# Block 0 of a feed-forward stack in split products, the state row by column groups, and a new order of the work around them

**Profile.** One profiled execution on the slowest core, in us unless ns is written; L12 is line 12 of the kernel. 1 busy time (PEld: TensorE's weight loads), 2 busy tenths in 40 slices (PEclk: granted clock), 3 DMA queues, 4 the chain that ended last, 5 costly groups with the idle time before them and its releaser, 6 DMA issues.

```text
span 108.9 us, 1983 instructions; the slowest of 8 cores (107.7 to 108.9 us)
## 1 busy us (share of the span) xinstructions
PE 101.6 (93%) x634; PEld 88.0 (81%) x634; DVE 79.2 (73%) x279; ACT 66.6 (61%) x175; POOL 44.2 (41%) x113
## 2 busy tenths in 40 slices
PE   6999969999999999999999999997988999999890
PEld 6999858887787678888798897965767999999790
DVE  0388925897976699769588995897867779777351
ACT  4102032989960655988898788467478788787700
POOL 6524077788885334140331432243271440342200
PEclk9999999999889999999999999999999999999999
DMA  1999999999800000000000000000000000000112
GB/s 27 191 334 338 287 276 301 285 326 298 292 6 0 0 0 3 6 0 3 0 0 0 6 0 0 0 0 0 0 0 6 0 0 0 0 3 6 48 48 96
DMA packets 3998, 8.68 MB, mean 80 GB/s; under 512 B 586, under 2 KB 1108, under 8 KB 3732
## 3 DMA queue, kind: packets, MB, share of 16 engines
q1 hardware_dynamic: 3988, 8.56, 26.2%
HBM read 8.03 MB, written 0.52 MB: 79 GB/s over the span
## 4 chain that ended last, share of the span: by engine, by line
PE 72%; DVE 10%; ACT 10%; POOL 4%; issue 1%; POOLq 0%; DVEq 0%
PE XA L614 7%; PE T L642 7%; PE T L543 6%; PE BB L568 5%; PE A L347 5%; PE BB L572 4%; PE A L359 4%; PE T L347 3%; ACT NRM L721 3%; DVE X L1274 3%; PE A L463 2%; ACT SQ L791 2%; POOL rstd L911 2%; PE XA L347 2%; PE XA L359 2%; PE A L354 2%
## 5 line engine op out<-in xcount | busy, mean ns | idle before, releaser
L917 POOL TENSOR_TENSOR rstd<-ss,mhalf 128x1 f32<-128x1 f32 x24 | 14.9, 632 | 30.5 <-ACT SQ L791 30.5
L911 POOL TENSOR_TENSOR rstd<-ve,mhalf 128x1 f32<-128x1 f32 x16 | 9.2, 586 | 18.7 <-ACT NRM L721 14.0
L814 ACT ACTIVATE G<-T,vec,gam 128x256 f32<-128x256 f32 x24 | 12.2, 561 | 4.2 <-PE T L543 4.2
L721 ACT ACTIVATE NRM<-X,sbias 128x256 f32<-128x256 f32 x12 | 6.1, 507 | 7.5 <-DVE sbias L1030 7.3
L543 PE MATMUL T<-ident,NRM 128*128 128x128 f32 x48 | 9.4, 295 | 1.0 <-ACT NRM L799 0.7
L1017 DVE CAST GH<-G 128x256 fp32r<-128x256 f32 x20 | 5.9, 293 | 5.1 <-ACT G L814 4.8
L543 PEld LDWEIGHTS T<-ident,NRM 128*128 128x128 f32 x48 | 5.0, 140 | 4.4 <-ACT NRM L799 3.8
L642 PE MATMUL T<-SQ 128*128 128x128 f32 x40 | 7.4, 372 | 1.0 <-DVE SQ L1318 1.0
L614 PE MATMUL XA<-CT,BN 128*128 128x256 f32 x32 | 8.2, 408 | 0.0
L642 PEld LDWEIGHTS T<-SQ 128*128 128x128 f32 x40 | 7.2, 284 | 1.0 <-DVE SQ L1318 1.0
L568 PE MATMUL BB<-GH,W 128*128 128x256 f32 x48 | 7.7, 281 | 0.0
(11 more groups left out here) (261 smaller groups left out, 288.3 us busy)
## 6 DMA issues: line engine op xcount, KB each, us to landing
QI<-q SPq DMA_DIRECT2D x6, 256.0 KB, 15.3
WF<-scales SPq DMA_DIRECT2D x6, 256.0 KB, 15.8
BN<-lru_b SPq DMA_DIRECT2D x1, 1024.0 KB, 10.6
CT<-lru_c SPq DMA_DIRECT2D x1, 1024.0 KB, 14.0
X<-x SPq DMA_DIRECT2D x2, 256.0 KB, 4.8
WFOLD<-w_fold SPq DMA_DIRECT2D x1, 512.0 KB, 6.0
WGATE<-w_gates SPq DMA_DIRECT2D x1, 512.0 KB, 6.9
WP<-w_p SPq DMA_DIRECT2D x2, 256.0 KB, 7.4
```

The source lines that it names most:

```text
L721: act.activation(NRM[:, t], X[:, t], ACT.Square, scale=1.0 / math.sqrt(D), bias=sbias[:, t:t + 1], accum_out=ve[:, t:t + 1]).then_inc(ln_v ...
L814: act.activation(G[j][:, c], T[:, c, 0:PT], ACT.Gelu, scale=gam[:, b, c:c + 1], bias=col(V_BET + b, c)).then_inc(g_done, 1)
L911: pool.tensor_tensor(rstd[:, t:t + 1], ve[:, t:t + 1], mhalf[:], ALU.pow).then_inc(ln_rstd, 1)
L917: pool.tensor_tensor(rstd[:, t:t + 1], ss[:, t:t + 1], mhalf[:], ALU.pow).then_inc(ff_rstd, 1)
```

**Starting point.**

| | before |
|---|---|
| time, median of 2 runs | 112.4 us (112.37 to 112.44) |
| profiled execution, its own time | 110.92 us |
| its span, slowest core (all: 107.7 to 108.9) | 108.9 us |
| TensorE busy | 101.6 us, 93% |
| TensorE weight loads busy | 88.0 us |
| VectorE busy | 79.2 us, 73% |
| ScalarE busy | 66.6 us, 61% |
| GpSimd busy | 44.2 us, 41% |
| chain that ended last: TensorE, VectorE, ScalarE, GpSimd | 72%, 10%, 10%, 4% |

**Computes.**

```python
x = x + rglru_mixer(_layernorm(x))   # projections, relu conv fold, gates, scan over 512 tokens, projection
x = x + _L0_ffn_ref(_layernorm(x), ...)
x = x + _L0_attn_b_ref(_layernorm(x), ...)
x = x + _L0_ffn_ref(_layernorm(x), ...)

# _L0_ffn_ref, six 256x256 weights w = (q / 7.5 - 1) * scale + lora_b @ lora_a
for blk in range(3):
    y = _qlora_linear(h, *weights(2 * blk))
    y = _layernorm(y, ln_gamma[blk], ln_beta[blk])
    y = jax.nn.gelu(y, approximate=False)
    y = _qlora_linear(y, *weights(2 * blk + 1))
    h = y + h

# _L0_attn_b_ref
xn_re = lam_re * x_re - lam_im * x_im + gammas * Bu_re
xn_im = lam_re * x_im + lam_im * x_re + gammas * Bu_im
y = 2.0 * (xn_re @ C_re.T - xn_im @ C_im.T) + u_in @ D.T
```

**Change tried.**

- The small vectors come in one transfer with the two matrices of the convolution fold, and weight 1 is loaded ahead of the bias rows. Fifteen warm-up products are made in place of twenty, and the first transpositions stand ahead of the fold. VectorE takes the statistics of the first pair before it waits for the vectors.
- ScalarE makes the decay of a pair before the second tanh of that pair.
- Block 0 of the first use of the stack takes the split products; the parts of weights 0 and 1 are made before it, and its input and its gelu are split as in the other blocks. Weight 0 is centred while it is split.
- The state row is made by eight products, whose stationary operand is 128x32 with one column in use, each written into one of four groups of 32 rows; ScalarE copies the sum, and the broadcast follows after the second piece of the recurrent unit's fold. VectorE's eight steps go.
- On VectorE, updates of `x` and their small operations stand ahead of work on weights and of the split of gelu; ScalarE has a matching order, with the halves of weights 2 to 5 at other places.

Its core (waits, banks and repeats cut):

```diff
@@ -79,9 +79,9 @@
 LN1, LN2, LN3, LN4 = range(4)
 NUPDATE = 4
 COPIED = (3, 2, 4, 5)
-CENTRED_LATE = (2, 4)
+CENTRED_LATE = (0, 2, 4)
 CHAIN = (5, 0, 6, 0, 0, 0)
-WARM_UP = 20
+WARM_UP = 15
 
 
...
 
         W = sb("W", [P, NW, 2, KC, D], F32R)
-        WFOLD = sb("WFOLD", [P, 2, KC, D])
+        FOLDVEC = sb("FOLDVEC", [P, 2 * KC * D + VW])
+        WFOLD = FOLDVEC[:, 0:2 * KC * D].rearrange("p (a k d) -> p a k d", a=2, k=KC)
+        vec = FOLDVEC[:, 2 * KC * D:]
         WP1 = sb("WP1", [P, KC, D])
         WC = sb("WC", [P, KC, D])
...
@@ -324,11 +324,12 @@
                 sy.dma_start(WF[i][:], sc_d[i]).then_inc(ld_sc[i], 16)
 
             ff_weight(0)
+            ff_weight(1)
             sy.wait_ge(rows_zero, 1)
             sy.dma_start(rows[0:NROW - 1], rows_d).then_inc(ld["rows"], 16)
             sy.dma_start(rows[LOW_ROW:LOW_ROW + NROW - 1], rows_d).then_inc(ld["rows"], 16)
             sy.dma_start(CT[:], c_d).then_inc(ld["c"], 16)
-            for i in range(1, NLIN):
+            for i in range(2, NLIN):
                 ff_weight(i)
             sy.dma_start(WD[:], dd_d).then_inc(ld["d"], 16)
             for t in range(NT):
...
-                if (use, b, j) == (0, 0, 0):
-                    pe.wait_ge(wf_done, 1)
-                elif j == 0 and (use == 0 or b == 0):
+                if use == 0 and j == 0:
                     pe.wait_ge(wf_hi, parts_of_weight(2 * b))
                     pe.wait_ge(wf_lo, parts_of_weight(2 * b))
                 if (use, b, j) == (0, 0, 1):
                     between()
                 for i in range(TPP):
                     ffa_row(use, b, j, i)
-                if (use, b) == (0, 0):
-                    for i in range(TPP):
-                        for k in range(KC):
-                            pe.wait_ge(n_hi, ln + KC * j + k + 1)
-                            ins = pe.matmul(out[i], H[j][:, k, i * P:(i + 1) * P], WF[0][:, k, :], start=False, stop=(k == KC - 1))
-                        ins.then_inc(a_mm, 1)
-                    return
-
                 def high_share(i, k):
...
@@ -616,12 +594,21 @@
                 if (c, half) == (KC - 1, 1):
                     ins.then_inc(lru_fold, 1)
 
+            def state_columns():
+
+                pe.wait_ge(state_done, 1)
+                pe.wait_ge(wf_done, 1)
+                for n in range(2 * SC):
+                    g = n % (P // RANK)
+                    ins = pe.matmul(XB[g * RANK:(g + 1) * RANK, 0, :], st[:, n, :], CT[:, n // SC, n % SC, :],
+                                    start=(n < P // RANK), stop=(n >= P // RANK), skip_group_check=True)
+                ins.then_inc(state_mm, 1)
+
             def state_row():
 
-                pe.wait_ge(x_done, NT + TPP)
                 pe.wait_ge(state_sum, 1)
                 pe.wait_ge(id_zero, 3)
-                pe.matmul(B[1][0:2 * LOW_ROW, 0:D], ones[:], st_out[:], start=True, stop=True).then_inc(lrow_mm, 1)
+                pe.matmul(XB[0:2 * LOW_ROW, 1, :], ones[:], st_out[:], start=True, stop=True).then_inc(lrow_mm, 1)
 
             def lru(t):
                 if t == 0:
...
@@ -660,8 +649,10 @@
             project3(0)
             lora(range(NLO, NLIN))
             project3(1)
+            state_columns()
             turn_norm(LN2, 0)
             fold_lru(1, 0)
+            state_row()
 
             def last_layer(use):
...
@@ -782,6 +773,11 @@
                     return
                 high(W_FF0 + i, WF[i][:], wf_hi)
 
+            def lru_row_high():
+                act.wait_ge(lrow_mm, 1)
+                act.wait_ge(id_zero, 3)
+                act.activation(lrow[0:2 * LOW_ROW], XB[0:2 * LOW_ROW, 1, :], ACT.Identity).then_inc(lrow_high, 1)
+
             def ff_squares(use, b, j):
 
...
@@ -814,19 +810,20 @@
                     act.activation(G[j][:, c], T[:, c, 0:PT], ACT.Gelu, scale=gam[:, b, c:c + 1],
                                    bias=col(V_BET + b, c)).then_inc(g_done, 1)
 
+            norm_copy(LN1, 0)
             act.wait_ge(fold_mm, KC)
             act.activation(WC[:], flat3(B[0]), ACT.Identity).then_inc(conv_copied, 1)
+            conv_out(0)
             norm_copy(LN1, 1)
-            conv_out(0)
+            gate_tanh_a(0)
             conv_out(1)
             act.wait_ge(logs_done, 1)
             act.activation(small[:, M_LMOD], logs[:, Z_NU], ACT.Exp, scale=-1.0).then_inc(lmod, 1)
-            gate_tanh_a(0)
+            decay(0)
             gate_tanh_x(0)
-            decay(0)
             gate_tanh_a(1)
+            decay(1)
             gate_tanh_x(1)
-            decay(1)
             for j in range(NPAIR):
                 input_weight(j)
             act.wait_ge(gam_ready, 1)
...
@@ -837,9 +834,15 @@
             ln_squares(LN2, 0)
             for i in COPIED[2:]:
                 lora_copy(i)
+            weight_high(0)
+            weight_high(1)
+            act.wait_ge(state_mm, 1)
+            act.activation(st_out[:], XB[:, 0, :], ACT.Identity).then_inc(state_sum, 1)
             for c in range(KC):
                 h_start_high(LN2, 0, c)
+            lru_row_high()
             ln_squares(LN2, 1)
+            weight_high(2)
             act.wait_ge(bias_sum, 1)
 
             def ffn_layers(use):
...
@@ -1117,17 +1122,6 @@
                 dve.tensor_scalar(bfac[:, 1], logs[:, Z_GL], -2.0, None, ALU.mult).then_inc(bfac_ready, 1)
                 dve.tensor_copy(th_hi[:], logs[:, Z_TH]).then_inc(logs_done, 1)
 
-            def state_rows():
-
-                dve.wait_ge(ld["c"], 16)
-                dve.wait_ge(state_done, 1)
-                yield from lts(st_out[:], CT[:, 0, 0], st[:, 0, 0:1])
-                parts = [(h, k) for h in range(2) for k in range(SC)]
-                for h, k in parts[1:-1]:
-                    yield from lstt(st_out[:], CT[:, h, k], st[:, h, k:k + 1], st_out[:], ALU.mult, ALU.add)
-                dve.scalar_tensor_tensor(out=st_out[:], in0=CT[:, 1, SC - 1], scalar=st[:, 1, SC - 1:SC], in1=st_out[:], op0=ALU.mult,
-                                         op1=ALU.add).then_inc(state_sum, 1)
-
             def bias_rows():
 
...
@@ -1182,15 +1176,7 @@
                     if c < KC - 1:
                         step(ins)
                 then(ins)
-                if i:
-                    dve.tensor_scalar(wsum[:, i], wsum[:, i], -1.0 / D, None, ALU.mult).then_inc(wf_done, 1)
-                    return
-                then(dve.tensor_scalar(wsum[:, i], wsum[:, i], -1.0 / D, None, ALU.mult))
-                for c in range(KC):
-                    ins = dve.tensor_scalar(w[:, c], w[:, c], wsum[:, i, c:c + 1], None, ALU.add)
-                    if c < KC - 1:
-                        step(ins)
-                ins.then_inc(wf_done, 1)
+                dve.tensor_scalar(wsum[:, i], wsum[:, i], -1.0 / D, None, ALU.mult).then_inc(wf_done, 1)
 
             def weight_low(i):
                 dve.wait_ge(wf_hi, parts_of_weight(i))
...
             def gelu_parts(use, b, j):
 
-                if (use, b) == (0, 0):
-                    return
                 n = gn(use, b, j)
+                if (use, b, j) == (0, NBLK - 1, 1):
+                    ln_norms(LN3, 0, (0,))
+                    residual(use, 1)
                 for c in range(KC):
                     dve.wait_ge(g_done, KC * (NPAIR * ffn(use, b) + j) + c + 1)
                     high(GH[j][:, c], G[j][:, c], g_hi)
...
@@ -1316,45 +1299,45 @@
 
 
             dve.memset(SQ[:, 0, 0:P], 0.0).then_inc(warm_set, 1)
+            dve.memset(st[:], 0.0).then_inc(st_zero, 1)
             dve.memset(quarter[:], 0.25)
             dve.memset(root_eps[:], math.sqrt(EPS))
-            dve.wait_ge(ld["vec"], 16)
+            ln_stats(LN1, 0)
+            ln_norms(LN1, 0)
+            dve.wait_ge(ld["fold"], 16)
             dve.tensor_scalar(gam[:], vec[:, V_GAM * KC:(V_GAM + NBLK) * KC].rearrange("p (v c) -> p v c", c=KC),
                               math.sqrt(D), None, ALU.mult).then_inc(gam_ready, 1)
             link(dve.tensor_scalar(hb[:], vec[:, V_BA * KC:(V_BX + 1) * KC].rearrange("p (v c) -> p v c", c=KC), 0.5, None,
                                    ALU.mult))
             dve.tensor_tensor(b13[:], vec[:, V_B1 * KC:(V_B1 + 1) * KC], vec[:, V_B3 * KC:(V_B3 + 1) * KC], ALU.add).then_inc(bias_sum, 1)
-            for _ in range(7):
+            beside(exp_chain, 4)
+            ln_stats(LN1, 1)
+            for _ in range(3):
                 beside(exp_chain, 1)
                 beside(decay_chain, 1)
-            ln_stats(LN1, 0)
-            beside(exp_chain, 2)
-            ln_norms(LN1, 0)
-            ln_stats(LN1, 1)
-            beside(exp_chain, 2)
-            for t in tiles(0):
-                dve.wait_ge(ln_turn, t + 1)
-                dve.tensor_copy(H[0][:, :, t * P:(t + 1) * P], norm_bank(LN1, t)).then_inc(n_hi, 1)
             ln_norms(LN1, 1)
             dve.wait_ge(bconv_mm, 1)
```

(116 more changed lines are left out.)

56 lines of the change are left out of this document (29 added, 27 removed).

**Forecast.** The prediction took TensorE to bound the kernel through most of its span. Its terms, 1.2 + 0.6 - 0.5 + 1.7 = 3.0 us won, took 112.4 to 109.4 us, range 107.0 to 111.9.

**After the run.** Change in run time: +1.2%.

| | before | after |
|---|---|---|
| time, median | 112.21 us (10 runs, 110.40 to 112.73) | 111.97 us (11 runs, 111.27 to 112.20) |
| first comparison, after / before | | 1.0122 (1.0085 to 1.0159) |
| both on another chip, clock full in all cores | 111.03 us | 111.39 us, ratio 1.0027 (0.9998 to 1.0057) |
| profiled execution, its own time; its span | 110.92; 108.9 us | 110.56; 108.8 us |
| TensorE, VectorE, ScalarE, GpSimd busy | 101.6, 79.2, 66.6, 44.2 us | 99.8, 79.7, 68.0, 45.6 us |

The first ratio can't be read without the clock: it sets the quickest runs of before, at 110.4 us, against runs after in every one of which two or more cores show a mean granted clock near 0.974. At full clock on one chip the change makes no difference that can be measured; the two profiled executions, 110.92 and 110.56 us, lie 0.3% apart.

The account below looks back on a forecast made before the run.

Parts of the forecast that it names:

- I count 1.2 us won: At the start: five fewer warm-up products and TensorE's 0.99 us idle for the convolution's output, partly held back; 1.2 us won.
- 0.5 lost: State row: eight more f32 products on TensorE, overlapping in four column groups, 1.0 us, half in a norm wait; 0.5 lost.
- 0.6 won: Block 0: sixteen products become split, about 1.1 us less, but VectorE must make splits earlier; 0.6 us won.
- 1.7 won: Last stretch, 64 to 80 us: state step, weight part and broadcast leave the chain, updates come earlier; 1.7 us won.
- The named way to no gain: Column groups don't overlap (3.4 us in a row) and weight parts delay block 0 by about 1 us, giving 112.8 us.

**Why the prediction was wrong.**

**The main cause, which the sum didn't have: GpSimd's chain of small operations.** GpSimd makes sine, cosine and state for the state row in one dependent chain, and only then the rstd of the second norm (the factor by which VectorE normalises). Before, core 4 ended the chain at 35.22 us and had the rstd at 36.27; VectorE used it at 36.67, behind an update of `x` that waited for TensorE's last projection of the mixer (its end: 36.95), so GpSimd showed in no wait. The change makes TensorE end that projection at 35.86 us and GpSimd end the chain at 36.72. Both the norm and the new state products then wait for it, and TensorE and VectorE idle together. With four of the chain's seven polynomial rounds left out, at full clock, the changed kernel went from 1.0027 to 0.9907 of the kernel before, that is 1.3 us, and block 0's first row, which had followed the chain by 4.62 or 4.63 us in every core, followed the projection by 3.82 or 3.83 us. The same cut in the kernel before changed nothing (0.9994, though at a lower clock).

**Why the chain came late.** In core 4 it started at 14.84 us in place of 13.82 and took 21.9 us in place of 21.4, so it ended 1.5 us later. It starts after VectorE's small operations on the vectors. Before, the vectors had a transfer of their own and were in use at 3.79 us in this core; now they come with the fold's matrices and are in use at 8.01. The change gives VectorE a new order at the start too; which of the two delays the chain was not tried apart. The prediction counted on the fold's load and VectorE's small operations as a brake on TensorE's start, and did not ask what else waits for them. An estimate from these rows: with the chain still ending at 35.22 us the row would have come 4.63 us later, at 39.85, and by the projection alone at 35.86 + 3.83 = 39.69. So of GpSimd's 1.66 us in this core (5.49 in place of 3.83) 1.5 us would be its own delay, and hardly any of it TensorE's earlier start.

**"I count 1.2 us won" at the start: the size was right, the worth was not.** The first gate product came 1.09 us earlier in core 4 and 1.38 in the mean of the eight. But the row hung on GpSimd: with five warm-up products put back the first gate product came 0.45 us later and the ratio was 1.0020 against 1.0027.

**"0.5 lost" for the state row: mis-sized by a factor of three.** Column groups do overlap: the sixteen instructions of eight f32 products take 1.00 us (35.41 to 36.41 with the chain cut), not 3.4. The Trainium skill's page "TensorEngine Tiling (Array Packing)", section "Tiling Modes", states that a 128x32 tiling gives four tiles that can work in parallel; the trace agrees, with 1.00 us. But none of it was hidden in a wait, and the broadcast added 0.58 us (38.73 to 39.31) between the fold and block 0, which the prediction had counted only as a gain where it was taken away. From the projection to the row it was 3.8 us with the row's work and 2.3 without, 1.5 us. Without the row's work 0.7 of these 1.5 us is lost again behind the first row (24.57 us to the last layer in place of 23.86), where ScalarE waits for VectorE's work on the weights. The row on VectorE had cost the kernel before 0.6 us (ratio 0.9947 without it).

**"0.6 won" in block 0: 0.08 us.** From the first row to the last layer core 4 took 23.96 us before and 23.88 after. Before, the chain that ended last stays on TensorE from that row to the squares of block 1's first pair, which begin 10.75 us after it (39.57 to 50.32). After, the products are shorter (1.43 us for the four of the first tiles, 41.69 to 43.12, in place of 1.73), but the chain leaves TensorE at the broadcast and passes through ScalarE, which splits the state row (0.38 us), takes the squares of the second norm (0.98) and makes half a part of weight 2 (0.49) before it squares block 0's first pair; the squares of block 1's first pair begin 10.60 us after the row (41.35 to 51.95). That this order on ScalarE is what took the gain was read from the chain and not tried.

**"1.7 won" in the last stretch: 1.1 us.** The mechanism held: 0.30 us before and 0.81 us behind the recurrent unit's first product, with the state steps and the weight parts out of the chain. That is a third less than forecast, and what took the rest was not tried.

**The named way to no gain** (groups that don't overlap, weight parts ahead of the norm that delay block 0 by 1 us) was not the one that came true: the groups overlap, and without state row and with a short chain the first row follows the projection by 2.3 us, no later than before. The work on weights showed only behind that row, by 0.7 us, and only in the kernels without the state row.

The sum with the measured terms, for core 4 at full clock: 1.09 + 0.08 + 0.30 + 0.81 won, 2.87 given back between projection and block 0, 0.59 us lost. Of the 2.87, 1.2 us is left with the chain cut (3.83 in place of 2.62) and 1.66 us is GpSimd's. In the mean of the eight cores 0.06 us is won where 3.0 were forecast: 1.26 us went to GpSimd, 0.70 to the state row beyond the 0.5 counted, 0.54 in block 0 and 0.64 in the last stretch, and the start brought 0.2 more than counted.

**What to carry to other kernels.**

Slack of an engine off the chain is a number of its own: before TensorE is moved forward by a microsecond, read for each consumer of another engine how long its result had been ready, here 0.40 us for the rstd of the second norm, and whether the same change delays that engine, here by 1.5 us. A merged load can be early for one reader and late for another, as here, where the vectors were in use at 8.01 us in place of 3.79, so follow every reader of both parts. Work given to the engine that bounds a stretch should stand where that engine waits, and its place has to be found in the trace after the other parts of the change, not in the one before.

**What the hardware showed.**

**The granted clock.** On one chip it fell to 0.81 of full speed, a value between the two levels (1.2 and 2.4 GHz), in all cores of the four kernels profiled on it (GpSimd's chain cut before and after the change, and the changed kernel without the state row, with the chain whole and cut), once in each core, and came back by itself. With GpSimd's chain cut in both, the windows of core 0, first the kernel before (stretch, its length, busy us and instructions of TensorE, its weight loads, VectorE, ScalarE and GpSimd, then granted clock, DMA share, GB/s):

```profile
12.00:20.00 8.00, 7.01 (x35) 5.98 (x35) 4.63 (x31) 2.15 (x7) 4.52 (x17) 1.00 0.99 295
20.00:28.00 8.00, 8.00 (x43) 6.72 (x45) 6.79 (x17) 7.22 (x14) 6.51 (x19) 0.97 1.03 328
28.00:36.00 8.00, 8.00 (x44) 6.27 (x38) 5.67 (x15) 3.99 (x8) 2.14 (x6) 0.81 0.11 40
36.00:44.00 8.00, 8.00 (x40) 6.27 (x37) 6.46 (x29) 4.14 (x14) 2.33 (x4) 0.87 0.00 0
```

and then the changed kernel:

```profile
12.00:20.00 8.00, 7.52 (x37) 6.47 (x36) 6.35 (x40) 4.13 (x11) 4.06 (x12) 1.00 1.01 317
20.00:28.00 8.00, 8.00 (x37) 6.53 (x40) 7.24 (x17) 5.75 (x10) 6.58 (x18) 0.82 0.96 325
28.00:36.00 8.00, 8.00 (x42) 6.27 (x36) 5.37 (x16) 3.95 (x9) 4.17 (x13) 0.82 0.07 28
36.00:44.00 8.00, 8.00 (x57) 5.70 (x54) 7.83 (x33) 5.11 (x16) 1.33 (x3) 1.00 0.01 2
```

In both TensorE had been busy since the first gate product when the clock fell. Read by single microseconds, it fell at 26 us before and at 20 us after the change, where TensorE is fuller from 12 to 20 us (7.52 in place of 7.01 us). The whole fall then lies ahead of the last projection: from the first gate product to the projection's end this core took 24.9 us in place of 24.4, and 22.24 at full clock. So of a first gate product 1.24 us earlier (13.91 against 15.15) 0.45 us was gone by the projection's end. The clock also decides which engine leads: in this state and without the state row, with the chain whole, the projection ended 1.5 to 3.0 us behind GpSimd's chain in seven cores and 0.87 us behind it in core 4, the only one where the first row came later for it (3.09 us after the projection in place of 2.3 to 2.5). That the fuller start brings the fall forward wasn't tried. The Trainium skill's page "TensorE: Matmul & The Clock Gate", section "Part 1: The HAM clock gate (the "warmup" mystery)", states that a whole die goes to a third state of 13/16, or 81.2%, when a third core of it starts dense products. The value agrees with 0.81 in these rows. The rest does not in every execution: in the profiled one of the kernel before, cores 2 and 3 were at 0.81 from 28 to 31 us and cores 0 and 1 of the same die at 1.00.

**A GpSimd operation takes longer beside VectorE.** Two operations of the same form in the changed kernel's timeline, core 4, and what VectorE did at the first of them:

```profile
34.21 0.69 DVE L1150 SCALAR_TENSOR_TENSOR WF<-QI,WF 128x512 f32<-128x512 int32 x1
34.33 0.64 POOL L980 TENSOR_TENSOR small<-small,FOLDVEC 128x4 f32<-128x4 f32 x1
...
35.93 0.20 POOL L980 TENSOR_TENSOR small<-small,FOLDVEC 128x4 f32<-128x4 f32 x1
```

Four numbers a partition take 0.64 us beside a VectorE operation that ends at 34.90, and 0.20 us with VectorE idle. The Trainium skill's page "SBUF — State Buffer", section "🔬 SBUF: two separate sides", states that a VectorE operation with two inputs in SBUF and a GpSimd operation take the port pair that they share one at a time; these rows agree. So the length of a chain of such operations on GpSimd depends on VectorE's work beside it: the whole chain took 21.3 to 21.9 us in the cores of the changed kernel at full clock.
